# Value state's update issued behind the 64-row matmul pairs, accumulated in the transposes' bank, and added to the state behind the mask

### What is the reference?

```python
xn = layernorm(x)
x = x + attn(xn) + ffn(xn)

# attn: gated slot attention, H = 4 heads, K = V = 256, M = 64 slots per head
q = swish(xn @ Wq); k = swish(xn @ Wk); v = xn @ Wv
f = log_sigmoid(xn @ Wf) / 8.0
s = 1.0 - exp(f)
def step(carry, inp):                       # scan over the tokens
    hk, hv = carry
    q_t, k_t, v_t, s_t, g_t = inp
    ge = exp(g_t)
    hk = hk * ge[:, :, None, :] + k_t[..., :, None] * s_t[..., None, :]
    p = softmax(einsum('bhk,bhkm->bhm', q_t * K**-0.5, hk))
    hv = hv * ge[..., :, None] + s_t[..., :, None] * v_t[..., None, :]
    return (hk, hv), einsum('bhm,bhmv->bhv', p, hv)
o = o * rsqrt(mean(o * o) + 1e-5) * g_norm_w
attn = o @ Wo

# ffn: xr, xk = mixes of x and the token before it
ffn = sigmoid(xr @ W_r) * (square(relu(xk @ W_k)) @ W_v)
```

### Which lines change?

`updates` is split. The update of the key state stays where it was. The update of the value state becomes `value_update`, which stands right behind `token_weights` of the same chunk, and writes to `pT`, read as 512 columns of float32, instead of `pO[1]`. Its wait for the values goes with it. `token_weights` no longer waits for the value state's addition; the transposes into `pT` (`slots_by_slot`, `weights_by_slot`) now wait for the addition of the chunk before. On VectorE `value_state`, which adds the update to `Gv`, moves from in front of the softmax weights' copy (or of the key state's decay) to behind `mask_b`. The number of matmuls and of VectorE's instructions stays. The hunks left out make the same edits in the second, third and last stage.

```diff
@@ -196,6 +196,7 @@
         pL = ps("pL", [128, 512])
         pO = [ps("pO0", [128, 512]), ps("pO1", [128, 512])]
         pT = ps("pT", [128, 1024], BF16)
+        pT_f = pT[:].bitcast(F32)
 
         S = {n: es.enter_context(nc.semaphore(n)) for n in SEMS}
         blk = es.enter_context(nc.Block())
@@ -542,6 +543,7 @@
 
             def slots_by_slot(s):
                 w.wait_ge(S["v_PtT"], 2 * s)
+                w.wait_ge(S["v_Gv"], 4 * s)
                 w.wait_ge(S["s_xT"], 6)
                 w.wait_ge(S["v_Sp"], s + 1)
                 for n in range(4):
@@ -569,13 +571,12 @@
                                      start=False, stop=(ii == 1))
                 m.then_inc(S["t_lg"], 1)
 
-            def updates(c):
+            def key_update(c):
                 s, j = c // 2, c % 2
                 w.wait_ge(S["s_xT"], 6)
                 w.wait_ge(S["s_e"], 2)
                 w.wait_ge(S["d_kT"], 16 * s)
                 w.wait_ge(S["v_Sp"], s + 1)
-                w.wait_ge(S["s_v"], 4 * s + 2 * j + 2)
                 w.wait_ge(S["s_ocp"], 2 * c)
                 for h in range(4):
                     for ii in (0, 1):
@@ -584,9 +585,13 @@
                                      rhs=Sp[:, j * 256 + h * 64:j * 256 + h * 64 + 64],
                                      start=True, stop=True)
                 m.then_inc(S["t_hk"], 1)
+
+            def value_update(c):
+                s, j = c // 2, c % 2
+                w.wait_ge(S["s_v"], 4 * s + 2 * j + 2)
                 for h in range(4):
                     p = (h % 2) * 64
-                    m = e.matmul(out=pO[1][p:p + 64, (h // 2) * 256:(h // 2) * 256 + 256],
+                    m = e.matmul(out=pT_f[p:p + 64, (h // 2) * 256:(h // 2) * 256 + 256],
                                  lhsT=Sp[:, j * 256 + h * 64:j * 256 + h * 64 + 64],
                                  rhs=v_of(s)[:, j * 1024 + h * 256:j * 1024 + h * 256 + 256],
                                  start=True, stop=True)
@@ -597,6 +602,7 @@
                 w.wait_ge(S["v_pt"], c + 1)
                 w.wait_ge(S["v_ST"], s + 1)
                 w.wait_ge(S["v_PtT"], c)
+                w.wait_ge(S["v_Gv"], 2 * c)
                 for n in (0, 1):
                     m = e.transpose(out=pT[:, n * 128:(n + 1) * 128], in_=Pt[j][:, n * 128:(n + 1) * 128],
                                     identity=identb[:])
@@ -622,7 +628,6 @@
                 w.wait_ge(S["s_ocp"], 2 * c)
                 if c < NCH - 1:
                     w.wait_ge(S["v_G"], c + 1)
-                    w.wait_ge(S["v_Gv"], 2 * c + 2)
                 for n in (0, 1):
                     for p in (0, 1):
                         half = slice(p * 64, p * 64 + 64)
@@ -703,13 +708,14 @@
             kf(0, 0)
             kf(0, 1)
             logits(0)
-            updates(0)
+            key_update(0)
             kf(0, 2)
             kf(0, 3)
             weights_by_slot(0)
             v(1, 3)
             vf(0, 0)
             token_weights(0)
+            value_update(0)
             vf(0, 1)
             read_out(0)
             logits(1)
@@ -717,10 +723,11 @@
             vf(0, 3)
 
             decays(1)
-            updates(1)
+            key_update(1)
             weights_by_slot(1)
             kf(1, 0)
             token_weights(1)
+            value_update(1)
             scores(2)
             kf(1, 1)
             read_out(1)
...
@@ -746,11 +754,12 @@
             for s in range(2, NS - 1):
                 c0, c1 = 2 * s, 2 * s + 1
                 q(s, 0)
-                updates(c0 - 1)
+                key_update(c0 - 1)
                 weights_by_slot(c0 - 1)
                 q(s, 1)
                 q(s, 2)
                 token_weights(c0 - 1)
+                value_update(c0 - 1)
                 q(s, 3)
                 k(s, 0)
                 read_out(c0 - 1)
@@ -773,13 +782,14 @@
                 wo(c0 - 1, 0)
                 wo(c0 - 1, 1)
                 logits(c0)
-                updates(c0)
+                key_update(c0)
                 kf(s, 2)
                 kf(s, 3)
                 weights_by_slot(c0)
                 v(s, 3)
                 vf(s, 0)
                 token_weights(c0)
+                value_update(c0)
                 vf(s, 1)
                 read_out(c0)
                 logits(c1)
...
@@ -918,7 +930,7 @@
                 for n in (0, 1):
                     half = slice(n * 256, (n + 1) * 256)
                     m = e.scalar_tensor_tensor(out=Gv[:, half], in0=Gv[:, half], scalar=last_gate(c + 3, n),
-                                               in1=pO[1][:, half], op0=ALU.mult, op1=ALU.add)
+                                               in1=pT_f[:, half], op0=ALU.mult, op1=ALU.add)
                     m.then_inc(S["v_Gv"], 1)
 
             def value_state_bf(c):
@@ -1103,11 +1115,11 @@
             logits(0)
             key_state(0)
             weights(0)
-            value_state(0)
             weights_by_slot(0)
             halve_wvt(1)
             gated_ffn(0, 0)
             mask_b(0)
+            value_state(0)
             key_decay(0)
             gated_ffn(0, 1)
             logits(1)
@@ -1121,8 +1133,8 @@
             mean_squares(0, first)
             weights_by_slot(1)
             key_state(1)
+            mask_b(1)
             value_state(1)
-            mask_b(1)
             key_decay(1)
             slots(1)
             mask_a(2)
...
@@ -1160,10 +1172,10 @@
                 mix_difference(s)
                 weights_by_slot(c0 - 1)
                 key_state(c0 - 1)
-                value_state(c0 - 1)
                 key_decay(c0 - 1)
                 mix_r(s, range(0, 4))
                 mask_b(c0 - 1)
+                value_state(c0 - 1)
                 mix_r(s, range(4, 8))
                 value_state_bf(c0 - 1)
                 weight_sums(c0 - 1)
@@ -1185,11 +1197,11 @@
                 logits(c0)
                 key_state(c0)
                 weights(c0)
-                value_state(c0)
                 weights_by_slot(c0)
                 key_decay(c0)
                 gated_ffn(s, 0)
                 mask_b(c0)
+                value_state(c0)
                 gated_ffn(s, 1)
                 logits(c1)
                 value_state_bf(c0)
...
```

More of the change, by code:

```diff
@@ L731, in _ @@
             logits(2)
-            updates(2)
+            key_update(2)
             wo(0, 0)
@@ L739, in _ @@
             token_weights(2)
+            value_update(2)
             vf(1, 1)
@@ L1138, in _ @@
             weights(2)
-            value_state(2)
             out_scale(0, last)
@@ L1148, in _ @@
             mask_b(2)
+            value_state(2)
             key_decay(2)
```

### What did one profiled run look like?

How to read it: one execution, slowest core, us unless ns; L and a number is a source line. 1 busy time by engine, 2 the same in 40 slices (tenths; PEclk the granted TensorE clock), 3 DMA queues, 4 the chain that set the end, 5 groups by cost and what they waited for, 6 DMA issues and landing times.

```text
span 954.3 us, 20063 instructions; the slowest of 8 cores (948.7 to 954.3 us)
## 1 busy us (share of the span) xinstructions
PE 911.9 (96%) x6988; PEld 598.1 (63%) x6988; DVE 582.0 (61%) x1293; ACT 399.2 (42%) x860; POOL 154.1 (16%) x144
## 2 busy tenths in 40 slices
PE   2899669999999999999999999999999999999998
PEld 1766346667675665767566576756667676666764
DVE  3612586656684765667476575756657575665764
ACT  1444323525354352534436244453525445352643
POOL 2201120120302112030211202112020211202012
PEclk9999989999999999999999999999999999999999
DMA  9999936252525515352551435345143433513322
GB/s 173 158 164 156 173 77 154 46 141 47 144 46 82 130 34 139 61 142 48 76 137 34 134 66 135 55 66 145 35 133 68 104 86 67 136 33 99 68 57 78
DMA packets 129331, 93.72 MB, mean 98 GB/s; under 512 B 104512, under 2 KB 109888, under 8 KB 129232
## 3 DMA queue, kind: packets, MB, share of 16 engines
q1 hardware_dynamic: 114512, 61.50, 26.0%
q0 software_dynamic: 14720, 30.94, 20.5%
HBM read 67.48 MB, written 16.81 MB: 88 GB/s over the span
## 4 chain that ended last, share of the span: by engine, by line
PE 85%; DMA 5%; issue 5%; DVE 2%; POOL 1%; SPq 0%; DVEq 0%; ACT 0%; POOLq 0%; ACTq 0%
PE pD L456 43%; PE pD L444 31%; DMA wvt_sb<-wvt 3%; PE pL L514 3%; DMA t_r<-x 2%; PE pO L640 1%; PE pA L539 1%; PE pO L589 1%; PE pL L567 1%; PE pO L582 1%; PE pO L629 1%; PE pA L617 1%; PE pT L601 1%; DVE bst L855 0%; PE pL L563 0%
## 5 line engine op out<-in xcount | busy, mean ns | idle before, releaser
L444 PE MATMUL pD<-xnT,wq_sb 128*128 128x256 bf16 x1024 | 121.5, 276 | 6.3 <-DMA wq_sb<-wq 5.0
L456 PE MATMUL pD<-wo_sb,oT 128*128 128x512 bf16 x512 | 119.8, 389 | 8.0 <-DMA oT<-o_bf 7.8
L456 PE MATMUL pD<-wvt_sb,kact 128*128 128x512 bf16 x512 | 119.8, 383 | 4.7 <-DVE wvt_sb L1080 4.7
L444 PE MATMUL pD<-xnT,wk_sb 128*128 128x256 bf16 x1024 | 116.9, 273 | 0.0
L456 PE MATMUL pD<-wv_sb,xnT 128*128 128x512 bf16 x512 | 115.4, 379 | 0.0
L444 PEld LDWEIGHTS pD<-xnT,wq_sb 128*128 128x128 bf16 x1024 | 99.4, 99 | 24.8 <-issue 9.6
L444 PE MATMUL pD<-xk,wkt_sb 128*128 128x256 bf16 x960 | 112.1, 273 | 0.0
L444 PEld LDWEIGHTS pD<-xnT,wk_sb 128*128 128x128 bf16 x1024 | 100.1, 98 | 11.6
L456 PE MATMUL pD<-wrt_sb,xr 128*128 128x512 bf16 x480 | 106.4, 379 | 0.0
L381 POOL TENSOR_TENSOR kact<-krelu 128x512 bf16<-128x512 bf16 x64 | 68.3, 1067 | 209.1 <-ACT krelu L1313 209.1
L444 PEld LDWEIGHTS pD<-xk,wkt_sb 128*128 128x128 bf16 x960 | 91.5, 98 | 12.9 <-issue 3.0
(11 more groups left out here) (146 smaller groups left out, 1165.2 us busy)
## 6 DMA issues: line engine op xcount, KB each, us to landing
out<-F SPq DMA_DIRECT2D x29, 512.0 KB, 4.6
xb<-x SPq DMA_DIRECT2D x28, 512.0 KB, 5.5
F<-x POOLq DMA_DIRECT2D x28, 512.0 KB, 6.1
lbc<-lamrow SPq DMA_DIRECT2D x16, 256.0 KB, 3.8
wq_sb<-wq POOLq DMA_DIRECT2D x2, 1024.0 KB, 22.3
wk_sb<-wk POOLq DMA_DIRECT2D x1, 2048.0 KB, 28.1
wrt_sb<-wrt POOLq DMA_DIRECT2D x1, 2048.0 KB, 25.5
wv_sb<-wv POOLq DMA_DIRECT2D x1, 2048.0 KB, 32.1
```

Source lines behind the costliest of these rows:

```text
L444: m = e.matmul(out=bank[:, t2 * 256:(t2 + 1) * 256], lhsT=wt[:, d * 1024 + (2 * g + t2) * 128:d * 1024 + (2 * g + t2) * 128 + 128], rhs=sr ...
L456: m = e.matmul(out=bank[:], lhsT=src(d), rhs=wt[:, d * 1024 + h2 * 512:d * 1024 + h2 * 512 + 512], start=(d == 0), stop=(d == 7))
```

### How fast was the old version?

| | |
|---|---|
| time, median of 3 runs | 958.28 us (956.99 to 1026.74) |
| the profiled execution's own time | 955.82 us |
| its span, slowest of 8 cores | 954.3 us (others 948.7 to 954.1) |
| TensorE (PE) busy | 911.9 us, 96% of the span |
| VectorE (DVE) busy | 582.0 us, 61% |
| ScalarE (ACT) busy | 399.2 us, 42% |
| GpSimd (POOL) busy | 154.1 us, 16% |
| chain that ended last | PE 85%, DMA 5%, issue 5%, DVE 2%, POOL 1% |
| mean granted clock of TensorE | 0.989 to 0.995 of full speed |
| value update (L589), 124 matmuls of 256 columns | 285 ns each by the records |

### Faster or slower?

New time over old: 1.0027, so close to no change.

| | before | after |
|---|---|---|
| time, median of 17 runs each | 956.44 us | 959.32 us |
| ratio after / before | | 1.0027 (95% interval 1.0021 to 1.0034) |
| span of the profiled execution, slowest core | 954.3 us | 956.0 us |
| TensorE busy | 911.9 us, 96% | 910.8 us, 95% |
| VectorE busy | 582.0 us | 582.3 us |

The change costs 0.27%, about 2.6 us. The ratio leaves out the executions of a slower state that both kernels show now and then (up to 1088.28 us), which the medians hold. TensorE and VectorE run as many instructions as before (6988 and 1293), and TensorE is busy 1.1 us less on the slowest core, so the loss is to be looked for in time that TensorE spends waiting.

What follows compares the result with a forecast made beforehand. TensorE, busy 96% of the span, was taken as the bound. Saving 0.09 us in each of 31 chunks gives 2.8 us, so likeliest 955.5 us, 8 times in 10 between 951.8 and 959.5.

Steps and rivals of the forecast that it cites:

- The saved change of array shape: On TensorE, rows' return and columns' entry (0.19 us) become one 0.10 us change, saving 0.09 us per chunk, 2.8 us over 31.
- The slower way that it named, rows to columns at 0.3 us: TensorE's rows-to-columns change drains fully with weight loads, 0.3 us instead of 0.19: adds 3.4 us, giving 961.7 us.
- I expect no new wait in the steady stages: VectorE has idle time each stage, and transposes waiting for the addition stand microseconds behind it, so no new steady-stage wait.

### Why was the prediction wrong?

The prediction expected a gain of 2.8 us, from 958.28 us (the median of three runs) to 955.5. By 17 runs of each kernel the change cost 2.6 us instead.

**The main cause.** The kernel became 0.27% slower (1.0021 to 1.0034) because the value update of each odd chunk had been covering the end of VectorE's softmax weight product, and the move took the cover away. Its 0.34 us had stood between the key update and the transposes that read that product. Without it TensorE came to the transposes 0.44 us earlier, and they began 0.50 us behind the key update's start instead of 0.23. The move thus brought them forward by only 0.17 us and put 0.34 us of value update elsewhere. With the product issued about 0.6 us earlier on VectorE and all else as in the change, the stall was gone, a steady stage took 55.91 us (56.12 before, 56.18 to 56.28 after the change) and the kernel ran at 0.998 of the time before (0.997 to 0.9989): by the starts of TensorE's groups 4.4 us less than with the change alone. The same move in the kernel before gave 0.9999 (0.999 to 1.0008).

**The saved change of array shape: right, in size too.** The prediction put the saving at 0.09 us for each chunk. In the trace the key update fell from 0.33 to 0.23 us from start to start, while the read-out's first half (0.31) and the value update (0.34) kept their times: 0.10 us. The stages with the stall removed are 0.21 us shorter than before, two chunks' worth. The Trainium skill, page "TensorEngine Tiling (Array Packing)", section "Key Properties", says that changing the tiling mode drains TensorE. The trace agrees in that each change takes time: about 0.10 us, whether from whole weights to half columns or from half rows to half columns.

**The slower way that it named, rows to columns at 0.3 us: did not happen.** The read-out's first half, which stands in front of that change, took 0.31 us from start to start as it had in front of a change back to whole weights.

**"I expect no new wait in the steady stages": this step failed.** The prediction read that nothing made TensorE wait before, and took the absence of a wait for slack. From the product's end (270.23) to the transposes (270.66) there were 0.43 us, and at least 0.14 us of them go by in any case before the transposes can start; that left 0.29 us of slack, and the change took 0.44 us of work out of the gap. In one odd chunk, that of the fourth stage, there was no slack at all: the transposes already came 0.09 us late, at 0.76 us behind the key update instead of 0.67, and at 0.85 after the change. The prediction looked at what the moved addition would delay on VectorE, and not at what the moved matmuls had been hiding on TensorE.

**The order of two waits was part of the stall.** The change added a wait for the value state's addition to the transposes, behind the wait for the product. The addition was long done, yet the transposes began 0.11 us later for it. With only the order turned round, the product's wait last, they began 0.39 us behind the key update instead of 0.50, and the kernel ran at 1.0 of the time before (0.9992 to 1.0009). The prediction held the added wait for free, because its condition is met microseconds earlier. So of the 0.27 us of stall, 0.16 were the product and 0.11 the order of two waits. Not all of that kernel's gain belongs to the change: in the last stage the kernel before already has another wait behind the product's, and the transposes begin 0.26 us behind the product's end; with the product's wait last they begin 0.15 us behind it, and the part from the last key update to the last group is 0.20 us shorter than in the full change.

**Smaller losses in the second and in the last stage.** In the second stage the moved addition stands in front of the key state's decay, and TensorE's wait for the decayed state grew from 0.29 to 0.73 us. The 0.34 us of value update there came out from in front of a wait for a transfer (1.99 us long, to 139.98 us, on core 0 before the change, so TensorE's idle stretches reach past the first 130 us), and its removal gained nothing there. The two are gone together when even chunks keep the old form; that they are 0.44 and 0.34 us is read from the traces, and no run parts them. In the last stage the transposes of the even chunk had waited for their product already (they began 2.68 us behind the key update before, 2.68 to 2.78 after), so taking the value update out from in front of them gained nothing and putting it behind them added: the part from the last key update to the last group grew from 28.20 to 28.57 us, about the 0.34 us of the value update.

**The sum.** From the second stage to the end the eight cores' starts give +2.60 us, beside 2.6 us by the timed ratio; for the other kernels the two agree within 0.2 us, save the one with the waits turned round (+0.9 by the starts, 0.0 by the ratio, at the edge of its interval). Had every chunk gained its 0.10 us, 31 of them would have given -3.1 us, close to the forecast of -2.8. Two small parts stay open, and no run says why: in some stages after the change a further 0.08 us appears in the transposes behind the stall (0.20 instead of 0.12 us), and on five of the eight cores the last even chunk's transposes come 0.10 us later (the 2.78).

### What carries over to other kernels?

Before moving a small group on the engine that is always busy, find what the group behind it waits for and measure from that producer's end to the consumer's start: the moved group can be the cover, and an engine without waits can be 0.3 us from one, or hide one. When a move uncovers a producer, move the producer too: here one reordered VectorE instruction turned +0.27% into -0.2%. On a queue with several waits in a row, put the one that is met last at the end, and look at starts, since modelled ends of short matmuls hide stalls of a few tenths of a microsecond.

### What did the runs show of the hardware?

- A semaphore wait whose condition is long met still costs 0.11 us on TensorE's queue when it comes behind the wait that is released last (transposes at 0.50 us against 0.39 with the order turned round). Where TensorE still had work in front of it, the same extra wait cost nothing that the starts show: the transposes of the slot weights got it too, and in the steady stages they begin 3.45 us behind the start of the group in front of them in both kernels; the semaphore instruction of that wait stands over 3 us ahead of them (244.36 against 248.01, core 0). The Trainium skill, page "Perfetto Trace Analysis", section "Identifying Dependency Chains", says that an instruction that waits on several engines may have separate semaphore instructions put in front of it for the further conditions. The trace agrees: in front of the stalled transposes the queue has two such instructions, 0.11 us apart (269.96 and 270.07 on core 0), and with the order turned round one, the other standing over a microsecond earlier.
- The first matmul behind the product's end came 0.14 us later when the product's wait was the last one (270.31 to 270.45) and 0.26 us later with another wait behind it (270.74 to 271.00). In the last stage the same two figures are 0.15 and 0.26.
- A stall of 0.27 us did not show as idle time in the waits. The Trainium skill, page "Perfetto Trace Analysis", section "Tensor Engine Instruction (MATMUL, LD_WEIGHTS)", says that the end time of a TensorE instruction is an estimate; the trace agrees, with eight matmuls that take 0.23 us from start to start and are given 0.40 us by the records.
- A change of the array's shape between half rows and half columns costs the same 0.10 us or so as one between either and the whole array: two pairs of 64-row matmuls took 0.31 us from start to start with either behind them, where 256 columns twice over would take 0.22 at the dense rate (an estimate from 8 matmuls of 512 columns in 1.74 us).
